# Four-layer graph network on eight cores: x rebuilt on chip from its transposed copy, half of a hidden layer moved to VectorE, loads and engine orders rearranged

## The diff under test

The load of x is dropped for both graphs; instead the transposed x is loaded for both, and TensorE turns it into PSUM, from where ScalarE and VectorE make x's two fp16 parts and ScalarE copies x in fp32 to SBUF (`x_copy`). The constants are loaded ahead of the adjacency. The relation rows use two banks of graph 0, and the turning of the adjacency no longer waits for them. The rest `w_lo` of the relation weights and that of x of graph 1 go from GpSimd to VectorE, and ScalarE's scaling of those weights in place is gone. In the GIN layer the fp32 value of the second 128 hidden columns is made by VectorE (`hidden_last`). A tanh of one element is put into ScalarE's list (`tables`). The lists of all five engines are reordered, of which the parts around these stages are shown.

```diff
+        first_use = sb("first_use", [P, 1])
...
-        graph[0].a_src, graph[0].xT_src = psum[:, 4:8], graph[0].bank[2]
-        graph[1].a_src, graph[1].xT_src = graph[1].a_in, graph[1].xT_in
+        graph[0].a_src, graph[0].x_src = psum[:, 4:8], graph[0].bank[2].rearrange("p (t c) -> p t c", t=T)
+        graph[1].a_src, graph[1].x_src = graph[1].a_in, graph[1].bank[3].rearrange("p (t c) -> p t c", t=T)
...
-            def x_load(g):
-                sp.dma_start(graph[g].x_in, x[g].rearrange("(t p) c -> p t c", p=P)).then_inc(x_loaded[g], 16)
...
-                (edges_load, 0), (edges_load, 1), (at_load, 0, 0), (consts_load,), (at_load, 0, 1), (x_load, 0),
-                (w_rel_load,), (w_gcn_load,), (biases_load,), (a_load, 1, 0), (at_load, 1, 0), (x_load, 1),
-                (at_load, 1, 1), (xT_load, 1), (a_load, 1, 1), (w_back_load,), (result_store, 0, 0),
-                (result_store, 0, 1), (result_store, 1, 0), (result_store, 1, 1)])
+                (edges_load, 0), (edges_load, 1), (consts_load,), (xT_load, 0), (at_load, 0, 0), (at_load, 0, 1),
+                (w_rel_load,), (xT_load, 1), (at_load, 1, 0), (a_load, 1, 0), (at_load, 1, 1), (a_load, 1, 1),
+                (biases_load,), (w_gcn_load,), (w_back_load,), (result_store, 0, 0), (result_store, 0, 1),
+                (result_store, 1, 0), (result_store, 1, 1)])
...
+                step(p.tensor_scalar(gin_b1_wide[:], vec[:, VEC_B1 + 1:VEC_B1 + 2], SX * SW, None, ALU.mult))
...
-            def w_rel_lo():
-                pool.wait_ge(s["w_rel_scaled"], 1)
-                lo_part(w_lo[:, 0:NRELW], w_raw[:, 0:NRELW], w_hi[:, 0:NRELW]).then_inc(s["w_rel_lo_done"], 1)
...
-            def x_scaled_last():
-
-                last = graph[GRAPHS - 1]
-                pool.wait_ge(x_loaded[GRAPHS - 1], 16)
-                x_scaled_at.append(step(p.tensor_scalar(last.x_bias, last.x_in, SX, None, ALU.mult)))
...
-            def x_lo_last():
-                last = graph[GRAPHS - 1]
-                pool.wait_ge(s["x_hi_done"], GRAPHS)
-                pool.wait_ge(pool_step, x_scaled_at[0])
-                lo_part(last.x[1], last.x_bias, last.x[0]).then_inc(x_lo_done[GRAPHS - 1], 1)
...
-                (constants,), (idents,), (vectors,), (w_rel_lo,), (x_and_bias, 0), (gcn_fold,), (x_scaled_last,),
-                (x_lo_last,), (x_and_bias, 1), (xT_lo_last,), (w_gcn_lo,), (weights_lo, 0), (weights_lo, 1),
-                (weights_lo, 2), (last_biases,), (gin_diagonal,), (weights_lo, 3), (weights_lo, 4), (weights_lo, 5),
-                (sums_of_taps, 0), (weights_lo, 6), (hidden_lo_first, 0), (tap_sums_lo, 0), (sums_of_taps, 1),
-                (hidden_lo_first, 1), (features, 0), (h1_lo, 0), (h1_sum, 0), (tap_sums_lo, 1), (x3T_and_shift, 0),
-                (h1_sum_lo, 0), (features, 1), (kernel_lo, 0, 0), (h1_lo, 1), (kernel_lo, 0, 1), (h1_sum, 1),
-                (kernel_lo, 0, 2), (x3T_and_shift, 1), (kernel_lo, 0, 3), (h1_sum_lo, 1), (kernel_lo, 1, 0),
-                (kernel_lo, 1, 1), (kernel_lo, 1, 2), (kernel_lo, 1, 3)])
+                (constants,), (idents,), (vectors,), (gcn_fold,), (x_and_bias, 0), (xT_lo_last,), (w_gcn_lo,),
+                (x_and_bias, 1), (weights_lo, 0), (weights_lo, 1), (weights_lo, 2), (weights_lo, 3), (weights_lo, 4),
+                (weights_lo, 5), (gin_diagonal,), (last_biases,), (hidden_lo_first, 0), (weights_lo, 6),
+                (sums_of_taps, 0), (sums_of_taps, 1), (features, 0), (hidden_lo_first, 1), (tap_sums_lo, 0),
+                (h1_sum, 0), (h1_lo, 0), (tap_sums_lo, 1), (x3T_and_shift, 0), (h1_sum_lo, 0), (features, 1),
+                (h1_sum, 1), (kernel_lo, 0, 0), (h1_lo, 1), (kernel_lo, 0, 1), (kernel_lo, 0, 2), (h1_sum_lo, 1),
+                (x3T_and_shift, 1), (kernel_lo, 0, 3), (kernel_lo, 1, 0), (kernel_lo, 1, 1), (kernel_lo, 1, 2),
+                (kernel_lo, 1, 3)])
...
+            def tables():
+                act.wait_ge(s["zeros_done"], 1)
+                nc.scalar.activation(first_use[:], zeros[:, 0:1], ACT.Tanh)
...
-                act.wait_ge(x_loaded[g], 16)
-                hi_from(graph[g].x[0], graph[g].x_in, SX).then_inc(s["x_hi_done"], 1)
+                act.wait_ge(s["x_psum"], g + 1)
+                hi_from(graph[g].x[0], graph[g].x_src, SX).then_inc(s["x_hi_done"], 1)
+
+            def x_copy(g):
+                act.wait_ge(x_lo_done[g], 1)
+                hi_from(graph[g].x_in, graph[g].x_src, 1.0).then_inc(s["x_copied"], 1)
...
 
             def xT_hi(g):
-                if g == 0:
-                    act.wait_ge(s["xT_psum"], 1)
-                else:
-                    act.wait_ge(xT_loaded[g], 16)
-                hi_from(graph[g].xT[0], graph[g].xT_src, SX).then_inc(s["xT_hi_done"], 1)
+                act.wait_ge(xT_loaded[g], 16)
+                hi_from(graph[g].xT[0], graph[g].xT_in, SX).then_inc(s["xT_hi_done"], 1)
...
-            def w_rel_scaled():
-
-                act.wait_ge(s["w_rel_hi_done"], 1)
-                hi_from(w_raw[:, 0:NRELW], w_raw[:, 0:NRELW], SW).then_inc(s["w_rel_scaled"], 1)
...
-                first, second = graph[1].bank[2], graph[1].bank[3]
+                first, second = graph[0].bank[0], graph[0].bank[1]
...
+                if k == 1:
+                    act.wait_ge(s["hid_last_done"], g + 1)
                 hidden_as(graph[g].hid_pair[0][k], g, k).then_inc(s["hid_hi_done"], 1)
 
-            def hidden(g, k):
-                act.wait_ge(s["hid_psum"], 2 * g + k + 1)
-                hidden_as(graph[g].hid[:, k], g, k).then_inc(s["hid_done"], 1)
+            def hidden_first(g):
+                act.wait_ge(s["hid_psum"], 2 * g + 1)
+                hidden_as(graph[g].hid[:, 0], g, 0).then_inc(s["hid_done"], 1)
...
-                (relation_rows,), (at_hi, 0, 0), (at_hi, 0, 1), (x_hi, 0), (a_hi, 0, 0), (xT_hi, 0), (w_rel_hi,),
-                (a_hi, 0, 1), (ax_hi, 0), (w_rel_scaled,), (sum_rows, 0), (a_hi, 1, 0), (bias_rows,), (atx_hi, 0),
...
-                (hidden, 0, 0), (hidden_hi, 0, 0), (hidden, 0, 1), (hidden_hi, 0, 1), (x2_hi, 1), (tap_sums_hi, 0),
-                (agg_hi, 1), (x3_first, 0), (hidden_hi, 1, 0), (x3T_hi, 0), (hidden_hi, 1, 1), (hidden, 1, 0),
-                (hidden, 1, 1), (features, 0), (h1_hi, 0), (h1, 0), (x3T_copy, 0), (left_rows, 0), (x3_first, 1),
...
+                (relation_rows,), (x_hi, 0), (xT_hi, 0), (at_hi, 0, 0), (x_copy, 0), (at_hi, 0, 1), (a_hi, 0, 0),
+                (a_hi, 0, 1), (w_rel_hi,), (at_hi, 1, 0), (x_hi, 1), (a_hi, 1, 0), (sum_rows, 0), (ax_hi, 0),
...
+                (hidden_hi, 0, 0), (hidden_first, 0), (hidden_hi, 0, 1), (w_back_scaled, 6), (x2_hi, 1),
+                (tap_sums_hi, 0), (tables,), (x3_first, 0), (x3T_hi, 0), (agg_hi, 1), (features, 0), (x3T_copy, 0),
+                (hidden_hi, 1, 0), (hidden_first, 1), (hidden_hi, 1, 1), (h1_hi, 0), (h1, 0), (left_rows, 0),
...
-            def x_lo_first():
-                first = graph[0]
-                dve.wait_ge(s["x_hi_done"], 1)
-                lo_from(first.x[1], first.x_in, first.x[0], SX).then_inc(x_lo_done[0], 1)
+            def x_lo(g):
+                b = graph[g]
+                dve.wait_ge(s["x_hi_done"], g + 1)
+                lo_from(b.x[1], b.x_src, b.x[0], SX).then_inc(x_lo_done[g], 1)
...
+            def w_rel_lo():
+                dve.wait_ge(s["w_rel_hi_done"], 1)
+                lo_from(w_lo[:, 0:NRELW], w_raw[:, 0:NRELW], w_hi[:, 0:NRELW], SW).then_inc(s["w_rel_lo_done"], 1)
...
+            def hidden_last(g):
+                b = graph[g]
+                dve.wait_ge(s["hid_psum"], 2 * g + 2)
+                dve.wait_ge(s["vectors_done"], 2)
+                v.tensor_scalar(b.hid[:, 1], b.bank[0], gin_b1_wide[:], 0.0, ALU.add, ALU.max)\
+                    .then_inc(s["hid_last_done"], 1)
+
             def hidden_lo_last(g):
                 b = graph[g]
                 dve.wait_ge(s["hid_hi_done"], 2 * g + 2)
-                dve.wait_ge(s["hid_done"], 2 * g + 2)
-                v.tensor_tensor(b.hid_pair[1][1], b.hid[:, 1], b.hid_pair[0][1], ALU.subtract)\
-                    .then_inc(s["hid_last_lo_done"], 1)
+                dve.wait_ge(s["hid_last_done"], g + 1)
+                lo_from(b.hid_pair[1][1], b.hid[:, 1], b.hid_pair[0][1]).then_inc(s["hid_last_lo_done"], 1)
 
...
-            def transpose_x():
-
-                b = graph[0]
-                pe.wait_ge(x_loaded[0], 16)
+            def transpose_x(g):
+
+                b = graph[g]
+                pe.wait_ge(xT_loaded[g], 16)
                 pe.wait_ge(s["consts_loaded"], 16)
-                for t in range(T):
-                    last = nc.tensor.transpose(tile(b.xT_src, t), b.x_in[:, t], ident_f)
-                last.then_inc(s["xT_psum"], 1)
+                if g == 1:
+                    pe.wait_ge(s["a_lo_done"], 2)
+                for t in range(T):
+                    last = nc.tensor.transpose(b.x_src[:, t], tile(b.xT_in, t), ident_f)
```

(59 more changed lines are left out.)

118 lines of the change are left out of this document (41 added, 77 removed).

## The program it belongs to

```python
x = _layernorm(x + L0(x, adj))     # 7 relations: adj, adj, a shift, their transposes, identity; max over them
x = _layernorm(x + L1(x, adj))     # two GCN layers and a skip
x = _layernorm(x + L2(x, adj))     # the GIN layer:
#   h = (1 + eps) * x + adj @ x                  # (512, 128)
#   h = relu(h @ W1 + b1)                        # W1 is 128 x 256: the 256 hidden columns
#   return h @ W2 + b2                           # W2 is 256 x 128
x = _layernorm(x + L3(x, adj))     # convolution of 17 taps, distance kernel from 3 features, GRU
```

## Baseline

| | before |
|---|---|
| median of 3 runs | 134.19 us (133.79 to 134.37) |
| the profiled execution's own time | 133.57 us |
| span of its slowest core (3) | 131.8 us |
| span of the quickest core (6) | 128.1 us |
| mean granted TensorE clock, core 3 | 0.977 |
| busy TensorE / VectorE / ScalarE / GpSimd | 109.8 / 95.5 / 81.7 / 70.8 us |
| bytes moved by the queue of the loads and stores | 8.00 MB |
| load of `consts` (82.5 KB), issue to landing | 6.1 us |

### Profiler output for the unedited kernel

One profiled execution on the slowest core, in us unless ns is written; L12 is line 12 of the kernel. 1 busy time (PEld: TensorE's weight loads), 2 busy tenths in 40 slices (PEclk: granted clock), 3 DMA queues, 4 the chain that ended last, 5 costly groups with the idle time before them and its releaser, 6 DMA issues.

```text
span 131.8 us, 2219 instructions; the slowest of 8 cores (128.1 to 131.8 us)
## 1 busy us (share of the span) xinstructions
PE 109.8 (83%) x729; PEld 67.3 (51%) x729; DVE 95.5 (72%) x284; ACT 81.7 (62%) x179; POOL 70.8 (54%) x119
## 2 busy tenths in 40 slices
PE   0976999899869999999959679699999999999120
PEld 0916744665337544644635147578984548553000
DVE  4005957999999998898699928853392729986992
ACT  0059679980577987688485495577778655353802
POOL 6048974999167039833733418898769634400000
PEclk9999999999999999999999999999999999999955
DMA  2898999930000000000000000000000000000022
GB/s 53 195 290 262 339 321 362 304 152 2 0 2 0 0 5 0 0 0 0 0 5 2 0 0 0 0 5 0 0 5 0 0 0 0 2 5 0 4 78 80
DMA packets 4716, 8.15 MB, mean 62 GB/s; under 512 B 320, under 2 KB 2624, under 8 KB 4576
## 3 DMA queue, kind: packets, MB, share of 16 engines
q1 hardware_dynamic: 4704, 8.00, 19.8%
HBM read 7.48 MB, written 0.52 MB: 61 GB/s over the span
## 4 chain that ended last, share of the span: by engine, by line
PE 63%; DVE 14%; ACT 7%; DMA 5%; issue 4%; POOL 3%; SPq 1%; DVEq 0%; POOLq 0%; ACTq 0%
PE psum L1374 19%; PE psum L1369 6%; PE psum L1370 6%; PE psum L1364 5%; DMA const_sb<-in_consts_dram 5%; PE psum L1365 4%; PE psum L1413 3%; PE psum L1434 3%; DVE stats L1023 3%; PE psum L1360 2%; PE psum L1359 2%; PE psum L1358 2%; PE psum L1387 2%; ACT pair_hi L614 1%; PE psum L1764 1%
## 5 line engine op out<-in xcount | busy, mean ns | idle before, releaser
L383 POOL TENSOR_TENSOR w_lo<-w_raw,w_hi 128x544 f16<-128x544 f32 (+4 forms) x9 | 12.1, 1349 | 11.3 <-ACT w_raw L614 11.3
L383 POOL TENSOR_TENSOR a_lo<-a_in,a_hi 128x512 f16<-128x512 f32 x8 | 10.2, 1271 | 7.2 <-ACT a_hi L614 7.2
L1370 PE MATMUL psum<-h_hi,w_lo 128*128 128x256 f16 (+1 forms) x52 | 11.7, 272 | 0.0
L1369 PE MATMUL psum<-h_hi,w_hi 128*128 128x256 f16 (+1 forms) x52 | 11.7, 273 | 0.0
L614 ACT ACTIVATE pair_hi<-psum 128x256 f16<-128x256 f32 (+1 forms) x15 | 6.8, 477 | 7.0 <-PE psum L1374 5.8
L1364 PE MATMUL psum<-at_hi,pair_hi 128*128 128x512 f16 x24 | 9.1, 380 | 0.7 <-ACT pair_hi L742 0.5
L1374 PE MATMUL psum<-at_hi,pair_lo 128*128 128x512 f16 x32 | 9.2, 379 | 0.0
L1212 DVE SCALAR_TENSOR_TENSOR a_in<-psum,at_in 128x512 f32<-128x512 f32 x8 | 5.4, 687 | 5.2 <-ACT psum L830 5.0
L1365 PE MATMUL psum<-at_lo,pair_hi 128*128 128x512 f16 x24 | 9.1, 379 | 0.0
L1091 DVE TENSOR_REDUCE row<-psum 128x128 f32<-128x896 f32 x8 | 8.7, 1084 | 0.2
L728 ACT ACTIVATE pair_hi<-row,shift,rstd 128x128 f16<-128x128 f32 x16 | 6.6, 482 | 3.0 <-DVE shift L1066 3.0
(11 more groups left out here) (249 smaller groups left out, 370.3 us busy)
## 6 DMA issues: line engine op xcount, KB each, us to landing
w_raw<-in_weights_dram SPq DMA_DIRECT2D x1, 2050.0 KB, 15.2
at_in<-in_adjT_dram SPq DMA_DIRECT2D x4, 512.0 KB, 10.2
a_in<-in_adj_dram SPq DMA_DIRECT2D x2, 512.0 KB, 11.6
bias_sb<-in_biases_dram SPq DMA_DIRECT2D x1, 578.0 KB, 11.7
row<-in_x_dram SPq DMA_DIRECT2D x2, 256.0 KB, 11.0
out_dram<-row SPq DMA_DIRECT2D x4, 128.0 KB, 1.9
w_raw<-in_weights_dram SPq DMA_DIRECT2D x1, 448.0 KB, 10.9
row<-in_xT_dram SPq DMA_DIRECT2D x1, 256.0 KB, 12.6
```

The costliest lines, as they stand in the source:

```text
L383: return nc.gpsimd.tensor_tensor(dst, src, hi, ALU.subtract)
L1369: nc.tensor.matmul(dst, weights[0], hi, start=start, stop=False)
L1370: nc.tensor.matmul(dst, weights[1], hi, start=False, stop=False)
```

## Timing with the edit

Faster: a run takes 0.69% less time than it did.

| | before | after |
|---|---|---|
| median on the same chip | 133.72 us (133.49 to 134.37) | 132.97 us (132.59 to 133.35) |
| ratio of the times, with its 95% interval | | 0.9931 (0.9906 to 0.9956) |
| the profiled execution's own time | 133.57 us | 133.01 us |
| span of the slowest core | 131.8 us (core 3) | 131.2 us (core 0) |
| span of the quickest core | 128.1 us | 129.0 us |

What follows compares the result with a forecast made beforehand. The prediction took the start as bound by the load queue, then TensorE and VectorE as nearly full. Terms -2.0 + 1.0 - 0.5 - 1.2 = -2.7 us, with some 0.5 us more, gave 131.0 us, range 128.2 to 134.2.

Steps and rivals of the forecast that it cites:

- -2.0 us forecast for the turning: Start: TensorE's turning of the adjacency waits for its own load alone and begins near 9 us, not 10.96; 2 us gained.
- +1.0 charged behind it: First layer: 1.0 us net lost to relation weights' rest and x's rest on VectorE and one more turn on TensorE.
- the warning that warm-up matmuls may hide some of it: Start, TensorE: warm-up matmuls may hide some of the 2 us gained by the earlier turning.
- The charge for VectorE: First layer: the relation weights' rest, moved from GpSimd, costs nearly full VectorE about 1.1 us; part of 1.0 us net.
- -0.5: GIN layer: passing one of ScalarE's four passes to VectorE saves 0.5 us; TensorE waited 0.54 us at 68.40.
- -1.2 us: GpSimd: putting graph 0's features ahead of a 1.16 us subtraction of graph 1 saves 1.2 us.
- 0.5 us for shorter waits of graph 1: Second graph: its shorter waits give some 0.5 us more, on top of the summed -2.7 us.
- the tanh at nothing: ScalarE: the tanh of one element gives nothing, since the table is loaded once already.
- The rival: First and GIN layers: full VectorE passes on about 3 us, warm-ups swallow the earlier start; 135.5 us, chance of slower 0.12.

## Afterwards

### Why the kernel gained 0.7% and not 2.4%

**The main cause.** The new start brings the kernel 2.6 us ahead by the end of layer 2's norm of graph 0 (57.09 us, not 59.73, on the slowest core), and the new GIN layer gives 2.8 us back: from there to TensorE's long full stretch it takes 23.29 us, not 20.51. Behind it 0.8 us is saved. The loss comes with the GIN layer and the orders from there on, not with the start: with the start of the kernel before and the changed GIN layer and later stages, the kernel took 136.24 us, 1.9% more than before, and showed the same waits of TensorE, 0.93, 1.38, 0.53 and 0.71 us, to a hundredth of a microsecond. On a core with full clock and on one with 0.93 the stretch lasted the same 23.29 us, so the clock has no part in its length. How the 2.8 us divide among the entries of the lists is in part argued, see below.

**The start: -2.0 us forecast for the turning, +1.0 charged behind it.** Net it is -2.6 instead of -1.0, but by another way. The forecast had the turning of the adjacency begin near 9 us instead of 10.96, with the warning that warm-up matmuls may hide some of it. They hid all of it: it began at 11.04 us. The transposed x landed at 7.5 us and was turned first, and then six warm-up matmuls that the list puts ahead of the turning ran until 11 us, although the first adjacency data can have been there from 8.9 us. The gain came behind: x's own turning (0.86 us) stood between the adjacency's turning and the first product, and now fills time that was a wait, the turning runs in 3.02 us, not 3.65, and the warm-ups behind it are 0.4 us quicker. So the first adjacency product comes 1.77 us sooner. By the first relation products 1.05 us of it are left, and after the first layer norm it is 1.74 us.

**The lateness of four cores.** The kernel's time is that of the slowest core, and before four of eight had their constants late. Core 6 turned at 8.81 us and core 3 at 10.96, 2.15 us apart, and at the end of layer 2's norm of graph 0 they were 3.49 us apart (56.24 and 59.73): a late start grew by 1.3 us. With the change all eight stand between 54.86 and 57.09 us. On core 6 the front gained 0.08 us only (56.24 to 56.16), on core 1 1.36. The four late cores end 0.3 to 0.9 us sooner, and three of the other four end 1.1 to 2.2 us later than before. So the change pays where the constants land late and costs on three of the four cores where they don't, as far as one profile of each kernel shows. The forecast had priced the wait of one core, and did not look at how the cores lay.

**The charge for VectorE, which was wrong.** The rest of the relation weights took VectorE 1.08 us, as estimated from a piece of 1024 elements (1.1). But no lag appeared: with the work off GpSimd, stretches are gone that VectorE had lost beside it. In the kernel before, VectorE (first fence) and GpSimd (second) on core 3:

```profile
22.93 1.52 DVE L936 SCALAR_TENSOR_TENSOR a_lo<-a_in,a_hi 128x1024 f16<-128x1024 f32 x1
...
32.02 1.24 DVE L1006 TENSOR_SCALAR sum_cols<-sums 128x16 f16<-128x16 f32 x1
```

```profile
23.33 2.26 POOL L513 TENSOR_TENSOR row<-row,bias_sb 128x512 f32<-128x512 f32 x1
...
31.06 2.16 POOL L513 TENSOR_TENSOR row<-row,bias_sb 128x512 f32<-128x512 f32 x1
```

The first took 1.52 us where the same piece takes 1.22, the second 1.24 where it takes 0.17 in the changed kernel; GpSimd's addition took 2.26 and takes 1.27. Together VectorE lost 1.4 us in these two. How the 2.6 us divide between the start and the end of these clashes was not measured apart: 1.05 us are there at the first relation products, and 1.6 us come behind them.

**The GIN layer: -0.5 and -1.2 us forecast, +2.8 measured. This is the step that failed.** What stands in it:

1. The pass moved from ScalarE to VectorE was to give 0.5 us. TensorE's wait ahead of the second hidden half grew from 0.54 to 0.93 us instead, since ScalarE's next pass now waits for VectorE's; the wait ahead of the first half fell from 0.92 to 0.35 us, but that is the new order of ScalarE's passes, and it is 0.35 with the move undone too. With that move alone undone the kernel took 132.31 us, no more than with it (132.97; the ratios to the kernel before are 0.9893 and 0.9931 with intervals that meet). The move gives nothing.
2. Three entries of graph 0's GIN layer now stand among VectorE's steps of graph 1's layer-2 norm, which then takes 5.05 us from its first addition, not 3.53, and TensorE waits 1.38 us for it. The new TensorE list also turns graph 0's GIN output ahead of the low part of graph 1's aggregate, and waits 1.75 us for it on a core with full clock. The forecast looked at the passes that it knew had moved, and not at whose list they delay. With two of the three behind that norm, it came 1.0 us sooner, but graph 0's own GIN norm 1.6 us later and the kernel took 135.38 us: of the two orders tried, each makes the other graph pay. The 1.38 us are not on the path that ends the middle, since on the core with full clock TensorE stands 1.75 us at the next place all the same; that path runs from graph 0's GIN norm through its features on GpSimd.
3. The features ahead of the hidden rest of graph 1 were to give 1.2 us. They do remove a wait of 1.09 us for the feature columns in the full stretch, more than the 0.8 us saved there, so that step was right where it looked. But the 3.9 us of features on GpSimd (75.31 to 79.22) now hold the rest, and TensorE waits 0.53 and 0.71 us at the entry. With the rest first, and the order of VectorE's and TensorE's lists adapted to it, the middle took 1.2 us less (to the same product 22.33 us, not 23.53; 20.51 before), but TensorE then waited 0.91 and 0.54 us inside the full stretch, and the kernel took 133.32 us. The wait is moved and not removed: the features are a chain of twelve small GpSimd operations, and in both orders some product waited for them or for what stood behind them.

**0.5 us for shorter waits of graph 1, and the tanh at nothing.** The second held: the profile has one table load, as before, and the tanh sits in a wait of ScalarE. The first has no wait to show for it: graph 1's GIN norm came 0.4 us later than before (84.64, not 84.27).

**The rival**, 135.5 us, had two parts. That the warm-up matmuls swallow the earlier start was right for the turning. That VectorE, being full, passes on what it is given, about 3 us, was wrong for the first layer. For the GIN layer it had the place and, by chance, the size: the loss there is 2.8 us, but with the pass taken back from VectorE it stays, as the waits come of the orders.

**Could the start's gain have been had alone?** Not whole, in the two orders tried. With the changed kernel's start and the old GIN layer and later orders the kernel took 135.31 us, and with GpSimd's pieces there put in another order 132.77. In the first, two additions of VectorE, both operands in SBUF, took 2.30 and 1.38 us beside GpSimd's pieces instead of 0.42 each. In the second these were clear (the kernel 2.5 us quicker), but two other VectorE groups took 1.34 and 2.06 us instead of 0.69 and 1.11 beside the moved pieces. Each of the two long additions ended 0.3 us behind the end of a GpSimd piece (64.34 behind 64.05, 65.63 behind 65.35), while GpSimd's pieces kept their 1.2 us: that fits additions that stood still beside a piece, and not ones that ran slowly.

The Trainium skill, "SBUF — State Buffer", says under "Who interferes with whom" that a VectorE instruction with two SBUF inputs contends with a GpSimd instruction that reads SBUF, under an exclusive lock, and that `tensor_scalar` can enter a mode in which it contends too. With that the traces agree: the additions, `a_lo` (1.52 instead of 1.22 us) and `at_lo` (1.34 instead of 0.69) are of the first kind. The `TENSOR_SCALAR` groups (1.24 instead of 0.17, 2.06 instead of 1.11) fit the second; whether they ran in that mode no trace here shows.

What stays open: whether an order of the GIN layer that is clear of both the waits and the clashes would keep the whole 2.6 us. No such order was tried, and above all none that puts TensorE's turn of graph 0's GIN output back behind the low part of graph 1's aggregate. That turn waited 1.75 us at full clock in the changed kernel and in four of the kernels tried beside it. Why the kernel with the pass put back on ScalarE reads 0.4% lower in ratio than the whole change is open too; the intervals meet, so it may be nothing. In its profile, from graph 1's GIN norm to graph 0's last norm it takes 38.7 us on all eight cores, and the changed kernel 39.4 to 39.6 us on three of them, by a lower clock in the full stretch.

### What to carry to other kernels

Split a kernel at a few marks that both traces have, and compare stretch by stretch, on the slowest core and on a quick one: a change of 0.7% was here one of -2.6, +2.8 and -0.8 us on the slowest cores, each with another cause, and a loss on three of the quick ones. When an entry is put ahead in one engine's list, read what stands behind it in that list and who waits for that, since the price lies there and not in the entry. And when the start gets earlier, look again for instructions of VectorE and GpSimd that read SBUF together: an order that was free of them at one timing was not at another.

### What the runs showed of the hardware

- Two VectorE additions of 128x256 fp32 from two SBUF operands took 3.59 us beside GpSimd subtractions and an addition, 0.75 without them; a VectorE instruction over 16 fp16 columns took 1.24 us beside a GpSimd addition of 128x512, 0.17 without. The one over 16 columns lost 1.07 us, a subtraction over 1024 columns 0.30: the loss did not go by the size of the instruction.
- A start 2.15 us later on four cores became 3.49 us by the end of the second layer's first norm. Part of it is the pace of TensorE. On both cores its 512-column matmuls came 0.43 us apart from 6.6 us on, which is 1.2 GHz. On core 6, which went on to turn without a wait, they came 0.22 us apart (2.4 GHz) from 12 us on; on core 3, which had been idle for 2.06 us before the turning, the half pace went on until 16.5 us, and the 16 turns took 3.65 us against 2.56. The granted clock reads 1.00 in both stretches (9 to 17.2 us on core 3, 12 to 17.2 on core 6), so this loss is read from the distances of the matmuls and not from that column.
- In the changed kernel the granted clock was 0.79 between 64 and 72 us on core 0 and 0.79 between 76 and 84 us on core 3. The first cost nothing, as TensorE waited 1.38 us there in any case and core 1, at full clock, waited 1.75 us at the next place; the second, in the full stretch, cost some 1.0 us, by the distance from graph 1's GIN norm to the last norm of the kernel (44.6 us on core 3, against 43.6 on core 0).
